# Last token groups finished inside the attention block, mask loads in four pieces, row maximum split by two-input operations

### What does this kernel compute?

```python
h = layernorm(x)
q, k, v = (h @ W.T + b for W, b in ((Wq, bq), (Wk, bk), (Wv, bv)))      # 16 heads each
scores = q @ k.T / sqrt(16)
diffs = abs(t[:, None] - t[None, :])
decay = einsum("hnqk,hn->hqk", clip(decay_params) ** diffs, softmax(mix_weights))
x = x + (softmax(scores * decay) @ v) @ Wo.T + bo
h = layernorm(x)
x = x + relu(h @ ternary(W1).T + b1) @ ternary(W2).T + b2
```

### Which lines change?

Three things are changed.

The row maximum's first fp16 part is formed by a scalar_tensor_tensor that adds a zero tile, in place of a tensor_scalar. Each mask is loaded by 4 DMAs of 992 columns in place of one of 3968.

The end of the token block is moved. The stores of q, k and v of the last group, the splits of the last two groups on GpSimd, and their stores are issued in the attention block. The buffers that they use (`home`, 48 KB a partition) outlive the token block, and become later the second stacks and `probs`. Waits for stores are split: rows (q, k, v) and raw parts, of the first sequence or of both. The constant rows of the second k stack come by a DMA from the first, in place of a second ScalarE copy.

```diff
 def load_head_mask(sp, row, mask, head, done):
-    sp.dma_start(mask[:], bass.AP(row.tensor, head * 2 * SEQ + 1, [[1, P], [1, MASK]])).then_inc(done, QUADS)
+    width = MASK // MASK_DMAS
+    for c in range(MASK_DMAS):
+        sp.dma_start(mask[:, c * width:(c + 1) * width],
+                     bass.AP(row.tensor, head * 2 * SEQ + 1 + c * width, [[1, P], [1, width]])).then_inc(done, QUADS)
...
 # token block, SyncE
-            for g in range(GROUPS):
-                store_v(g)
+            for g in range(GROUPS - 1):
+                proj.store_v(sp, g)
...
-            store_raw(GROUPS - 1)
             sp.wait_ge(later_in, 2 * QUADS)
...
 # token block, GpSimd
-            for g in range(GROUPS):
-                split_raw(g)
+            for g in range(GROUPS - proj.LAST):      # LAST = 2
+                proj.split_raw(pool, g)
...
 # attention block, SyncE
+            proj.store_v(sp, GROUPS - 1)
+            proj.store_qk(sp, GROUPS - 1)
             for x in range(2):
                 builder.load_levels(sp, x)
-            builder.wait_stores(sp)
             load_max_pass(1, 0)
+            proj.wait_rows(sp, GROUPS // BATCH)
             load_v(0, 0)
+            builder.load(sp, 1)
+            for g in range(GROUPS - proj.LAST, GROUPS):
+                proj.store_raw(sp, g)
             for x in range(2):
                 load_q(0, 1, x)
-            builder.load(sp, 1)
+            sp.wait_ge(const_ready, 1)
+            proj.wait_rows(sp, GROUPS)
+            proj.wait_raw(sp, GROUPS)
+            sp.dma_start(k_stack[1][STACK:STACK + MAXROWS], k_stack[0][STACK:STACK + MAXROWS]).then_inc(const_in, QUADS)
...
 # attention block, GpSimd
             pool.sem_inc(diag_ready, 1)
+            for g in range(GROUPS - proj.LAST, GROUPS):
+                proj.split_raw(pool, g)
             for s in range(-LEAD, 0):
                 keep_diag(s, 0)
...
 # attention block, ScalarE
             act.wait_ge(unit_ready, 1)
-            builder.wait_stores(act)
-            for h in range(2):
-                rows = k_stack[h][STACK:STACK + MAXROWS].rearrange("p l x -> p (l x)")
-                nc.scalar.copy(rows, unit[STACK:STACK + MAXROWS].broadcast_to([MAXROWS, DEPTH * SEQ])
-                               ).then_inc(const_ready, 1)
+            rows = k_stack[0][STACK:STACK + MAXROWS].rearrange("p l x -> p (l x)")
+            nc.scalar.copy(rows, unit[STACK:STACK + MAXROWS].broadcast_to([MAXROWS, DEPTH * SEQ])).then_inc(const_ready, 1)
...
 # attention block, VectorE, split_max
-                nc.vector.tensor_scalar(hi, row, -1.0 / MAXUNIT, None, ALU.mult).then_inc(max_hi, 1)
+                nc.vector.scalar_tensor_tensor(out=hi, in0=row, scalar=-1.0 / MAXUNIT,
+                                               in1=zero[:].unsqueeze(2).broadcast_to([P, DEPTH, UNIT_SLOTS]),
+                                               op0=ALU.mult, op1=ALU.add).then_inc(max_hi, 1)
...
 # attention block, TensorE
+                        if (i, u) == (0, 2):
+                            pe.wait_ge(const_in, QUADS)
```

More of the change, by code:

```diff
@@ L47 @@
 RAW_DMAS = 8
+MASK_DMAS = 4
 ROWS = DECAYS * HEAD_DIM
@@ L81, in load_head_mask, with __init__, stacks, xt @@
 def load_head_mask(sp, row, mask, head, done):
-    sp.dma_start(mask[:], bass.AP(row.tensor, head * 2 * SEQ + 1, [[1, P], [1, MASK]])).then_inc(done, QUADS)
+    width = MASK // MASK_DMAS
+    for c in range(MASK_DMAS):
+        sp.dma_start(mask[:, c * width:(c + 1) * width],
+                     bass.AP(row.tensor, head * 2 * SEQ + 1 + c * width, [[1, P], [1, width]])).then_inc(done, QUADS)
+class Projections:
+    STORES = 3
+    LAST = 2
+    def __init__(self, nc, scr, sb, sem):
+        self.nc, self.scr = nc, scr
+        self.home = sb("late", [P, 3 * SEQ * 2])
+        size = 2 * 2 * GROUP
+        self.raw_out = self.home[:, 0:2 * size].bitcast(F16).rearrange("p (k u a m x) -> p k u a m x", k=2, u=2, a=2, m=2)
+        self.q_out, self.k_out = (self.home[:, n * size:(n + 1) * size].rearrange("p (u m x) -> p u m x", u=2, m=2)
+                                  for n in (2, 3))
+        self.v_out = self.home[:, 4 * size:5 * size].rearrange("p (u t e) -> p u t e", u=2, t=TILES)
+        self.v_taken, self.q_taken, self.k_taken = sem("v_taken"), sem("q_taken"), sem("k_taken")
+        self.raw_hi, self.raw_ready = sem("raw_hi"), sem("raw_ready")
+        self.stored = [sem(f"stored{u}") for u in range(2)]
+        self.raw_stored = [sem(f"raw_stored{u}") for u in range(2)]
+    def stacks(self):
+        q, k = (self.home[0:STACK + MAXROWS, n * 2 * SEQ:(n + 1) * 2 * SEQ].bitcast(F16) for n in range(2))
+        return (q.rearrange("p (s l x) -> p s l x", s=2, l=DEPTH), k.rearrange("p (l x) -> p l x", l=DEPTH))
+    def xt(self):
+        return [self.home[:, n * 1024:(n + 1) * 1024].bitcast(F16).rearrange("p (u c x) -> p u c x", u=2, c=EC) for n in (10, 11)]
+    def probs(self):
+        return self.home[:, 4 * SEQ:6 * SEQ].rearrange("p (t x) -> p t x", t=4)
+    def place(self, g):
+        return g // (GROUPS // BATCH), g % (GROUPS // BATCH), g % 2
+    def store_v(self, sp, g):
+        b, gg, u = self.place(g)
+        sp.wait_ge(self.v_taken, 2 * g + 2)
+        sp.dma_start(self.scr["v"][b][:, gg * TILES:(gg + 1) * TILES], self.v_out[:, u]).then_inc(self.stored[u], QUADS)
+    def store_qk(self, sp, g):
+        b, gg, u = self.place(g)
+        at = gg * GROUP
+        sp.wait_ge(self.k_taken, 2 * g + 2)
+        sp.dma_start(self.scr["k"][b, :, :, at:at + GROUP].rearrange("m p t -> p m t"), self.k_out[:, u]
+                     ).then_inc(self.stored[u], QUADS)
+        sp.wait_ge(self.q_taken, 2 * g + 2)
+        sp.dma_start(self.scr["q"][b, :, :, at:at + GROUP].rearrange("m p t -> p m t"), self.q_out[:, u]
+                     ).then_inc(self.stored[u], QUADS)
+    def split_raw(self, pool, g):
+        u = g % 2
+        for kind, out, taken in ((1, self.k_out, self.k_taken), (0, self.q_out, self.q_taken)):
+            pool.wait_ge(taken, 2 * g + 2)
+            if g >= 2:
+                pool.wait_ge(self.raw_stored[u], g // 2 * 2 * QUADS)
+            hi, lo = (self.raw_out[:, kind, u, a] for a in range(2))
+            self.nc.gpsimd.tensor_copy(hi, out[:, u]).then_inc(self.raw_hi, 1)
+            pool.wait_ge(self.raw_hi, 2 * g + 2 - kind)
+            self.nc.gpsimd.tensor_tensor(lo, out[:, u], hi, ALU.subtract).then_inc(self.raw_ready, 1)
+    def store_raw(self, sp, g):
+        b, gg, u = self.place(g)
+        for kind in (1, 0):
+            at = gg % 2 * HALF + gg // 2 * GROUP if kind else gg * GROUP
+            sp.wait_ge(self.raw_ready, 2 * g + 2 - kind)
+            sp.dma_start(self.scr["raw"][b, kind, :, :, :, at:at + GROUP].rearrange("a m p t -> p a m t"),
+                         self.raw_out[:, kind, u]).then_inc(self.raw_stored[u], QUADS)
+    def wait_rows(self, eng, groups):
+        for u in range(2):
+            eng.wait_ge(self.stored[u], groups // 2 * self.STORES * QUADS)
+    def wait_raw(self, eng, groups):
+        for u in range(2):
+            eng.wait_ge(self.raw_stored[u], groups // 2 * 2 * QUADS)
@@ L104, in __init__ @@
         self.raw_in, self.mask_in = sem("raw_in0"), sem("mask_in0")
-        self.stored = [sem(f"stored{u}") for u in range(2)]
-        self.raw_stored = [sem(f"raw_stored{u}") for u in range(2)]
         self.k_in, self.q_in = ([sem(f"{n}_in0_{x}") for x in range(2)] for n in ("k", "q"))
@@ L149, in load_part @@
             sp.dma_start(dst, part[row:row + ROWS, level:level + count, first:first + columns]).then_inc(done, QUADS)
[L151 to L157, removed]
     def load_levels(self, sp, x):
@@ L233, in rest, with token_block @@
                                      self.half_view(self.hi[:, level], level, side), ALU.subtract).then_inc(self.lo_ready, 1)
-def token_block(nc, a, keep, builder, scr):
+def token_block(nc, a, keep, builder, proj, scr):
     ident, wo_hi, wo_lo = keep["ident"], keep["wo_hi"], keep["wo_lo"]
@@ L246, in sem @@
             return ctx.enter_context(nc.semaphore(name))
[L248 to L251, removed]
         wn = sb("wn", [P, 4, EC, EMBED])
@@ L270, in token_block @@
         x = sb("x_tokens", [P, XBUFS, TILES, EMBED])
-        xt_hi = sb("xt_hi", [P, 2, EC, GROUP], F16)
-        xt_lo = sb("xt_lo", [P, 2, EC, GROUP], F16)
+        xt_hi, xt_lo = proj.xt()
         stats = sb("stats", [P, 2, TILES, 6])
@@ L290, in token_block @@
         row_loaded, row_step, row_ready, row_stored = sem("row_loaded"), sem("row_step"), sem("row_ready"), sem("row_stored")
-        raw_hi, raw_ready = sem("raw_hi"), sem("raw_ready")
-        raw_stored = builder.raw_stored
+        raw_stored, raw_ready = proj.raw_stored, proj.raw_ready
+        q_out, k_out, v_out = proj.q_out, proj.k_out, proj.v_out
         rows_in = [sem(f"first_rows{g}") for g in range(4)]
         x_loaded = [sem(f"x_loaded{u}") for u in range(XBUFS)]
-        stored = builder.stored
+        stored = proj.stored
```

(49 more changed lines are left out.)

### What does the profiler show before the change?

How to read it: one execution, slowest core, us unless ns; L and a number is a source line. 1 busy time by engine, 2 the same in 40 slices (tenths; PEclk the granted TensorE clock), 3 DMA queues, 4 the chain that set the end, 5 groups by cost and what they waited for, 6 DMA issues and landing times.

```text
span 1929.2 us, 31199 instructions
## 1 busy us (share of the span) xinstructions
PE 1713.2 (89%) x10834; PEld 587.6 (30%) x10834; DVE 1533.6 (79%) x2637; ACT 1435.0 (74%) x2670; POOL 915.8 (47%) x915
## 2 busy tenths in 40 slices
PE   7827999998989989989898989999899999898998
PEld 5401222222222222222232222222222222233666
DVE  5766888787878787878787878888787878797885
ACT  6534878687878787878787877788787878787655
POOL 6732637363646464554545463636363636443010
PEclk9957999899999999999899999999999999999999
DMA  6967574656656665758484847575747565572540
GB/s 209 324 215 171 151 166 132 163 138 162 155 141 153 152 159 138 181 125 192 113 200 121 184 129 163 151 169 138 173 121 173 144 164 146 135 198 58 157 124 33
DMA packets 181389, 299.99 MB, mean 155 GB/s; under 512 B 90576, under 2 KB 114000, under 8 KB 166992
## 3 DMA queue, kind: packets, MB, share of 16 engines
q1 hardware_dynamic: 175152, 296.81, 60.7%
q10 hardware_dynamic: 6080, 1.19, 0.4%
HBM read 152.18 MB, written 42.99 MB: 101 GB/s over the span
## 4 chain that ended last, share of the span: by engine, by line
PE 59%; DVE 15%; issue 9%; DMA 5%; SPq 3%; ACT 2%; POOL 1%; DVEq 0%; ACTq 0%
PE tile L1611 21%; PE ring L1626 20%; PE ring L1580 11%; DVE masked L1376 5%; DMA q_stack<-max_rows 4%; DVE unseen L1376 4%; DVE max_parts L1394 3%; SPq L149 2%; PE tile L1608 2%; PE ring L1696 2%; PE tile L1678 1%; ACT probs L1330 1%; DVE qk L1463 1%; DMA q_stack<-lo 1%; DMA table_in<-table_scratch 1%
## 5 line engine op out<-in xcount | busy, mean ns | idle before, releaser
L1330 ACT ACTIVATE probs<-tile 128x512 f32<-128x512 f32 x2048 | 1107.7, 603 | 339.8 <-PE tile L1611 228.1
L1376 DVE CUSTOM_DVE_ANT_0 masked<-ring,mask 128x1024 f32<-128x1024 f32 x512 | 625.4, 1222 | 180.1 <-PE ring L1580 160.6
L1611 PE MATMUL tile<-q_stack,k_stack 98*128 98x512 f16 (+2 forms) x2560 | 648.3, 340 | 75.4 <-issue 54.9
L1376 DVE CUSTOM_DVE_ANT_0 unseen<-ring,mask 128x1024 bf16<-128x1024 f32 x512 | 625.4, 1221 | 111.7 <-PE ring L1580 111.6
L1626 PE MATMUL ring<-probs,v_ones 128*32 128x512 f32 x4096 | 575.8, 635 | 0.1
L1158 POOL COPY diag<-masked 128x128 f32<-128x128 f32 x512 | 150.1, 293 | 795.3 <-DVE part_max L1376 785.1
L1580 PE MATMUL ring<-k_raw,q_raw 64*128 64x512 f16 x2048 | 353.8, 399 | 98.5 <-DVE part_max L1376 72.5
L1611 PEld LDWEIGHTS tile<-q_stack,k_stack 98*128 98x128 f16 x2560 | 201.6, 99 | 716.3 <-ACT probs L1330 454.8
L213 POOL TENSOR_TENSOR decayed<-qk,table_in 128x1024 f32<-128x1024 f32 x120 | 284.1, 2367 | 9.3 <-DMA table_in<-table_scratch 9.3
L232 POOL TENSOR_TENSOR lo<-decayed,hi 128x1024 f16<-128x1024 f32 x120 | 256.3, 2136 | 0.0
L1580 PEld LDWEIGHTS ring<-k_raw,q_raw 64*128 64x128 f16 x2048 | 91.6, 94 | 277.9 <-DVE part_max L1376 150.5
(11 more groups left out here) (151 smaller groups left out, 1001.9 us busy)
## 6 DMA issues: line engine op xcount, KB each, us to landing
mask<-mask_row_scratch SPq DMA_DIRECT2D x32, 1984.0 KB, 19.9
k_stack<-hi SPq DMA_DIRECT2D x128, 256.0 KB, 5.2
q_stack<-hi SPq DMA_DIRECT2D x256, 128.0 KB, 4.7
table_in<-table_scratch SPq DMA_DIRECT2D x64, 256.0 KB, 8.5
q_raw<-raw_scratch SPq DMA_DIRECT2D x128, 128.0 KB
k_stack<-lo SPq DMA_DIRECT2D x64, 256.0 KB, 4.2
q_stack<-lo SPq DMA_DIRECT2D x128, 128.0 KB, 3.9
out_scratch<-heads_out SPq DMA_DIRECT2D x64, 256.0 KB, 5.7
```

The costliest lines, as they stand in the source:

```text
L1330: nc.scalar.activation(probs[:, (2 * s + x // 2) % 4, x % 2 * 512:(x % 2 + 1) * 512], tile[:, n % TILE_BANKS], ACT.Exp, scale=1.0 / (SCALE ...
L1376: nc.vector.tensor_tensor_reduce(out=masked[:, b % 2] if diagonal else unseen[:], in0=pair, in1=factor, scale=1.0, scalar=-3.0e38, op0=ALU ...
L1611: last = nc.tensor.matmul(out, k_stack[h][:, level, kb * P:(kb + 1) * P], q_stack[h][:, half, level, first - half * HALF:first - half * HA ...
```

### How long did it take before?

| what | value |
|---|---|
| time, median of 3 runs | 1926.46 us (1925.45 to 1927.16) |
| the profiled execution: its time, its span | 1931.35 us, 1929.2 us |
| busy: PE, DVE, ACT, POOL | 89%, 79%, 74%, 47% of the span |
| mean granted TensorE clock | 0.94 of full speed |
| last q_out of the token block written by ScalarE | 102.96 us + 1.26 |
| first VectorE instruction of the attention block | 124.04 us |
| mask load: size, issue to landing | 1984 KB, 19.9 us (median) |
| `max_parts` first part (L1394): mean, least, largest of 64 | 845, 181, 1951 ns |
| `max_parts` second part (L1396): least, median, largest of 64 | 191, 192, 2053 ns |

### What happened to the run time?

New time over old: 0.9940, so faster.

| | before | after |
|---|---|---|
| median of 20 runs each, in turn on the same chips | 1927.95 us (1918.90 to 1939.71) | 1918.37 us (1904.96 to 1933.68) |
| after / before | | 0.9940, 95% interval 0.9919 to 0.9961 |
| the profiled execution: its time, its span | 1931.35, 1929.2 us | 1910.07, 1908.3 us |
| mean granted TensorE clock | 0.94 | 0.95 |
| mask load: size, issue to landing (median) | 1984 KB, 19.9 us | four of 496 KB, 7.5 us |

The kernel is 0.60% faster, 11.6 us of 1928, with an interval of 7.5 to 15.6 us. The ratio is worked out over the fast executions (one of the changed kernel, of 1933.68 us, was in a slower state), and not from the two medians, which lie 9.6 us apart. Single executions of one kernel lie more than 20 us apart here, so the 21 us between the two profiled executions are not the effect; only the medians of many runs are.

What follows compares the result with a forecast made beforehand. The prediction took TensorE to bound the steady steps, stopped mainly by waits for the row maxima. From 1926.5 us it took 30 for the mask, 10 for the token block's end and 0 for the split: 1886 us, 8 in 10 between 1852 and 1923.

Steps and rivals of the forecast that it cites:

- the three terms: Gains forecast: 30 us from masks in four pieces, 10 us from moving the token block's end, 0 from the two-input operation.
- the moved end: Token block's end: attention block can start near 105 us instead of 124, most of 19 us not gained at once; 10 us.
- the two-input split: Row maxima on VectorE: a second two-input operation will be held by GpSimd's operation like the existing one; gain 0.
- The mask term: Steady steps: mask rows a quarter as long give the small DMA its turns sooner; about half of 65.8 us back, 30 us.
- 65.8 us of waits: TensorE's stops for row maxima: 54.9 us in 15 unattributed waits, 10.9 us in 8 waits for the DMA into q_stack.
- The way to the other side: Four DMAs a mask cost SyncE's queue about 3 us more each, delaying stack loads; about 1948 us; chance of slower 0.11.

### Why was the prediction right and where it was wrong?

The direction was right, and 1918.37 us lies inside the range of 1852 to 1923, but the forecast of 1886 stood for a gain of 40 us, and 11.6 us were measured. That the range held is luck: two of the three terms were wrong. The main cause of the measured gain is the mask in four pieces by columns: alone it took the kernel from 1931.27 to 1918.74 us (ratio 0.9931, which is 13.3 us, interval 0.9907 to 0.9956), while the moved end alone gave 0.9997 and the two-input split alone 0.9991, both with 1 in their interval.

**The mask term, 30 us, failed in its mechanism and so in its size.** The prediction said that rows a quarter as long would give the small DMA of the row maxima its turns sooner, and that half of TensorE's 65.8 us of waits would come back. That the mask holds up the small DMA was right: with 30 of the 32 mask loads left out the kernel was 75 us faster (one run). The step that failed is "with rows a quarter as long, each turn comes sooner". One DMA a mask with rows cut to that length gave 1925.04 us beside 1921.52 (ratio 1.0018, interval 0.9997 to 1.0038), with 65.3 us of waits (56.5 + 8.8). What counts is when the mask's bytes are handed over: one DMA of whole rows, with the second head's mask of each step issued only after the small DMA had landed, gave 1861.13 us beside 1926.87 (ratio 0.9677, which is 62 us). The four pieces move this moment only a little. Each piece needs an issue of its own, 6.41 us for the four against 1.43 us for one, so part of the mask comes later, but the first piece still goes out beside the small DMA. The waits fell from 65.8 to 58.2 us, 7.6 us where 30 were forecast. That the later pieces are the way in which the four gain is inferred from these runs (short rows alone do nothing, later bytes do much); no run changed only the time between the pieces.

**The price of a stop was read too small.** The prediction took 65.8 us of waits as all there was to win. Without the masks 43.8 us of waits went (65.8 - 22.0) but 75 us of time. Behind a stop of 4.00 us TensorE ran at a granted clock of 0.50 for 4.37 us; over that whole unit of work the clock was 0.91, and 1.00 without masks, and TensorE was busy 1.7 us longer for the same work. Whether this also makes up the gap between the 7.6 us less waiting and the 13.3 us less time of the four pieces is not shown: 13.3 us is a figure of many runs, the 7.6 us of one trace each, and the clock of these units stayed at 0.88 to 0.95.

**The moved end, 10 us, was wrong.** Alone it gave a ratio of 0.9997 (interval 0.9972 to 1.0021), so nothing that was seen, and at most some 5 us. The prediction rightly saw that GpSimd's late splits would hold VectorE (7.44 us), and still counted on 10 us. The step that failed is that an earlier first score is an earlier end. With the end moved alone the first scores came 3.0 us earlier (155.88 for 158.85 us), and the end of the first unit did not move (193.56 for 193.73 us). With those splits left out of the changed kernel the first scores came another 6.2 us earlier, and the end of the first unit did not move either (190.50 us, 190.44 with them). ScalarE's first cast for the next pair overwrites what the stack loads read, so it waits for them, the second head's last, 10.5 us in the changed kernel, and behind it stand the exponentials. The last load that it waits for was issued at 172.96 us before and at 180.97 us with the moved end alone. It landed sooner after its issue, and the cast began at 184.26 and 184.19 us. Ahead of these loads the new buffers must be stored out, the loads for the next pair stand in SyncE's queue, and that queue stood for 13.62 us (from 138.40 us) in the issue of the first load after the second head's first mask and a load of v. In every run that mask was loaded, so what it costs at the start is not shown. The block began 9 to 12 us sooner, but its slowest chain ended no sooner with the end moved alone, and 3.3 us sooner in the one trace of the whole change.

**The two-input split of the row maxima, 0 us, was right, for the reason given.** Alone it gave a ratio of 0.9991 (interval 0.9970 to 1.0012). A two-input operation had been seen held until GpSimd's ended, and the new one is held too: at most 2.00 us, and a mean of 877 ns for 845 before. The Trainium skill, page "SBUF — State Buffer", section "SBUF: two separate sides", says that a VectorE operation with two SBUF inputs takes the port pair shared with GpSimd against a GpSimd operation that reads SBUF, and that the loser is blocked for the whole instruction. The trace agrees: the operation ended at 168.84 us, GpSimd's at 168.81.

**The way to the other side** was that four issues a mask would hold up SyncE's queue and the loads behind them, for a time of about 1948 us. In the unit shown, the four issues took 5.0 us more than the one (6.41 for 1.43), but between 200 and 1740 us the only waits of TensorE, VectorE and ScalarE that are put to a DMA are still those for the row maxima. The four pieces alone were faster on the whole, so a loss from it, if there is one, is smaller than their gain.

### What carries over to other kernels?

When a small transfer on the critical path waits beside a large one, first try to issue the large one later: that was worth 62 us here, nearly five times what cutting it in four gave. Price a stop of TensorE by the length of the whole unit, with the granted clock beside it, and not by the wait alone. When a stage is started earlier, look for the load that is waited for last in it: an earlier first result was worth nothing here, because that load landed no sooner.

### What did the runs show of the hardware that was not expected?

- A large DMA cut by partitions was slow: four DMAs of 32 rows of 15,872 bytes moved 184 to 186 GB/s with the DMA engines as busy as those that moved 286 GB/s for one DMA of 128 rows, and the kernel went from 1928.83 to 2124.67 us. The Trainium skill, page "SBUF — State Buffer", section "Door 1: The DMA port swizzle", says that 32 partitions reach 8 of SBUF's 16 DMA ports and 128 reach all. The trace agrees with that in direction; its rates are of all transfers in the stretch.
- The length of a row, 15,872 or 3,968 bytes, made no difference to the waits for a small DMA of another queue beside it: 65.8 and 65.3 us.
- After a stop of 4.00 us in TensorE the same eight products took 1.94 us in place of 1.06, at a granted clock of 0.50. In the kernel without masks after the first pair the waits for row maxima were at most 2.4 us long, and the clock was 1.00 over 13 of the 15 units in whose middle a mask is otherwise issued (0.88 to 0.94 in all 15 with the masks).
